# Expert tiles of a mixture-of-experts layer: the last 64 features by the low weights as pairs of 64-row products

## The edit

The low weights by the tail (`w1l` with part 1) are no longer a product on 128 rows for each chunk. For an even chunk the product is on rows 0 to 63, for an odd chunk on rows 64 to 127, issued one behind the other after both chunks' other products. The odd chunks' weights are first copied by ScalarE to a tile of their own (`odd_tail`), for the tile to come, between `affine_rows` and the gelus of the middle pair; the register load of the expert number is moved ahead with it. Each chunk of a pair has a bank of its own for its result, four banks in place of two. The product low by low of the tail falls away.

```diff
--- before.py
+++ after.py
@@ -1381,11 +1381,13 @@
         idg = [sb(f"idg{i}", [P, 2], U32) for i in range(3)]
         eh = [sb(f"eh{i}", [P, 2, T], F16) for i in range(2)]
         el = [sb(f"el{i}", [P, 2, T], F16) for i in range(2)]
+        odd_tail = [sb(f"odd_tail{i}", [P, CH // 2, P], F16) for i in range(2)]
         yo = [sb(f"yo{i}", [P, 2, dim], F32) for i in range(3)]
 
         bank = [ctx.enter_context(nc.psum_tensor(f"f_bank{i}", [P, 512], F32)) for i in range(8)]
         p1, p2, tx, tm, pg, pos = bank[0:2], bank[2:4], bank[4], bank[5], bank[6], bank[7]
         tg = bank[4:6]
+        ep = [bank[0:2], bank[6:8]]
 
         consts = sem("consts")
         first_s = sem("first_s")
@@ -1437,6 +1439,7 @@
         eh_s = sem("eh_s")
         el_s = sem("el_s")
         e1_s = sem("e1_s")
+        odd_s = sem("odd_s")
         ehf_s = sem("ehf_s")
         ehh_s = sem("ehh_s")
         ehl_s = sem("ehl_s")
@@ -1684,19 +1687,27 @@
                 wait(act, e1_s, q + 1)
                 wait(act, ehl_s, q - 2)
                 for c in (2 * pair, 2 * pair + 1):
-                    act.activation(hf[pair][:, c % 2, :], p1[q % 2][:, (c % 2) * T:(c % 2) * T + T], ACT.Gelu,
+                    act.activation(hf[pair][:, c % 2, :], ep[q % 2][c % 2][:, 0:T], ACT.Gelu,
                                    bias=b1c[:, bass.ds(e, 1), c], scale=1.0 / WSCALE).then_inc(ehf_s, 1)
 
+            def odd_tails(i, e):
+                odd = w1l[tail:P, bass.ds(e, 1), 1, :].rearrange("p a (c t x) -> p (a c) t x", t=2, x=P)[:, :, 1, :]
+                act.copy(odd_tail[i % 2][tail:P], odd).then_inc(odd_s, 1)
+
             act.wait_ge(tab_s, TABLES)
+            coming = act.value_load(expert_i[0:1, 0:1], min_val=0, max_val=n_exp - 1)
+            odd_tails(0, coming)
             affine_rows(0)
             for i in range(NT + 1):
                 if i >= 1:
                     expert_hidden(i - 1, 2, e)
                 if i < NT:
-                    e = act.value_load(expert_i[0:1, i:i + 1], min_val=0, max_val=n_exp - 1)
+                    e = coming
                     expert_hidden(i, 0, e)
                     if i + 1 < NT:
                         affine_rows(i + 1)
+                        coming = act.value_load(expert_i[0:1, i + 1:i + 2], min_val=0, max_val=n_exp - 1)
+                        odd_tails(i + 1, coming)
                     expert_hidden(i, 1, e)
 
         @block.vector
@@ -2093,11 +2104,15 @@
                 def weights(w, part):
                     return w[:, bass.ds(e, 1), part, cs].rearrange("p a c -> p (a c)")
 
-                ins = products(pe, p1[q % 2][:, (c % 2) * T:(c % 2) * T + T],
-                               [(weights(w1h, 0), h[:, 0, :]), (weights(w1l, 0), h[:, 0, :]), (weights(w1h, 0), l[:, 0, :]),
-                                (weights(w1h, 1), l[:, 1, :]), (weights(w1l, 1), l[:, 1, :])])
+                for n, (w, part, x) in enumerate(((w1h, 0, h), (w1l, 0, h), (w1h, 0, l), (w1h, 1, l))):
+                    pe.matmul(ep[q % 2][c % 2][:, 0:T], weights(w, part), x[:, part, :], start=(n == 0), stop=False)
                 if c % 2 == 1:
-                    ins.then_inc(e1_s, 1)
+                    wait(pe, odd_s, i + 1)
+                    cs = slice((c - 1) * P, c * P)
+                    pe.matmul(ep[q % 2][0][:, 0:T], w1l[0:tail, bass.ds(e, 1), 1, cs].rearrange("p a c -> p (a c)"),
+                              h[0:tail, 1, :], start=False, stop=True)
+                    pe.matmul(ep[q % 2][1][:, 0:T], odd_tail[i % 2][tail:P, c // 2, :],
+                              h[tail:P, 1, :], start=False, stop=True).then_inc(e1_s, 1)
 
             def expert_second(i, c, e):
                 t, first = c // 3, 2 * (c % 3)
```

## The program it belongs to

```python
xm = _ln(x, ln2_g, ln2_b)
logits = xm @ gate_w.T + gate_b
topv, topi = jax.lax.top_k(logits, TOPK)           # 2 of 4 experts
gates = jax.nn.softmax(topv, axis=-1)
...
for e in range(NEXP):                              # E = 192, HID = 768
    he = jax.nn.gelu(xm @ exp_w1[e] + exp_b1[e], approximate=False)
    oe = he @ exp_w2[e] + exp_b2[e]
    moe_out = moe_out + comb[..., e:e + 1] * oe
return x + moe_out
```

## The kernel as it stood

| | |
|---|---|
| median of 3 runs (lowest, highest) | 3131.01 us (3118.5, 3137.04) |
| profiled execution, its span | 3169.6 us |
| busy, share of the span: PE, PEld, DVE, ACT, POOL | 87%, 67%, 73%, 59%, 53% |
| busy in 2700 to 2800 us (expert stage): PE, PEld, DVE, ACT, POOL | 98.88, 89.71, 78.03, 48.33, 45.90 us |
| granted clock in 2700 to 2800 us | 1.00 |
| starts of successive first products, second products (timeline) | 0.11 us, 0.08 us |
| one product of 49x196 on 49 rows (L836), mean | 254 ns |
| PE waits for DVE f_hl L1934, 2300 to 3150 us | 12.0 us in 41 times |
| ScalarE steps: 128x256 (L1687), 128x392 (L576), mean of one | 472 ns, 591 ns |
| indirect DMA of yo, issue to landing, median | 3.6 us |

### Its profile

One profiled execution on the slowest core, in us unless ns is written; L12 is line 12 of the kernel. 1 busy time (PEld: TensorE's weight loads), 2 busy tenths in 40 slices (PEclk: granted clock), 3 DMA queues, 4 the chain that ended last, 5 costly groups with the idle time before them and its releaser, 6 DMA issues. The chain is left out here.

```text
span 3169.6 us, 95506 instructions
## 1 busy us (share of the span) xinstructions
PE 2756.1 (87%) x31491; PEld 2128.4 (67%) x31491; DVE 2320.9 (73%) x5326; ACT 1878.0 (59%) x3798; POOL 1671.7 (53%) x1957
## 2 busy tenths in 40 slices
PE   4999379998999988989998858988984999999998
PEld 3888345555555555555555538888874888888887
DVE  4888477887878787878787726766655777777776
ACT  3888256676666666666666637666642444444443
POOL 2777325455554666666666441556554444444444
PEclk8999688999999999999999969999986999999999
DMA  5564245667666666677767635444433444444443
GB/s 140 162 188 125 58 111 136 157 151 161 147 153 151 157 165 160 159 170 163 162 162 164 152 81 139 135 128 132 129 107 95 67 67 67 68 67 67 67 67 50
DMA packets 515433, 395.07 MB, mean 125 GB/s; under 512 B 223136, under 2 KB 488386, under 8 KB 515138
## 3 DMA queue, kind: packets, MB, share of 16 engines
q1 hardware_dynamic: 431426, 310.47, 40.2%
q0 software_dynamic: 38496, 46.38, 8.3%
q10 hardware_dynamic: 45216, 34.34, 4.6%
HBM read 232.59 MB, written 155.42 MB: 122 GB/s over the span
## 5 line engine op out<-in xcount | busy, mean ns | idle before, releaser
L701 DVE TENSOR_REDUCE a_mx<-a_mxp 98x4 f32<-98x784 f32 x768 | 747.5, 973 | 278.5 <-PE a_mxp L850 275.3
L540 ACT ACTIVATE a_pt<-a_st 98x784 f32<-98x784 f32 x768 | 633.9, 825 | 364.9 <-PE a_st L836 363.8
L1609 POOL DMA_INDIRECT out_dram<-f_yo,f_idg x202 | 329.8, 1633 | 417.2 <-DVE f_yo L1950 380.7
L481 POOL TENSOR_TENSOR a_cf<-a_ctxs,a_rec 128x1176 f32<-128x1176 f32 x64 | 171.5, 2680 | 456.1 <-DMA a_rec<-a_recip 456.1
L1687 ACT ACTIVATE f_hf<-f_bank,f_b1c 128x256 f32<-128x256 f32 x606 | 253.9, 472 | 236.5 <-PE f_bank L924 236.3
L865 PE MATMUL a_pv<-a_pt,a_vp 98*32 98x196 f32 x6144 | 359.6, 353 | 5.4 <-issue 4.4
L836 PE MATMUL a_st<-a_qst,a_kst 49*128 49x196 f16 x3072 | 268.1, 254 | 78.8 <-DMA a_qst<-a_mrow 54.2
L2112 PE MATMUL f_bank<-f_w2h,f_hh 128*128 x1212 | 298.9, 247 | 14.4 <-DVE f_hl L1934 13.0
L2113 PE MATMUL f_bank<-f_w2h,f_hl 128*128 x1212 | 298.2, 246 | 0.0
L2114 PE MATMUL f_bank<-f_w2l,f_hh 128*128 x1212 | 298.2, 246 | 0.0
L850 PE MATMUL a_mxp<-a_kst,a_qst 48*128 48x196 f16 x3072 | 264.9, 251 | 27.5 <-DVE a_mx L701 22.7
(11 more groups left out here) (324 smaller groups left out, 8367.6 us busy)
## 6 DMA issues: line engine op xcount, KB each, us to landing
a_rec<-a_recip SPq DMA_DIRECT2D x256, 147.0 KB, 4.9
t_rows<-in_x_dram SPq DMA_DIRECT2D x84, 392.0 KB, 5.9
a_qst<-a_qk SPq DMA_DIRECT2D x256, 110.2 KB, 3.1
a_kst<-a_qk SPq DMA_DIRECT2D x256, 110.2 KB, 3.8
f_xg<-f_listed SPq DMA_DIRECT2D x101, 264.0 KB
a_qk<-a_qkh SPq DMA_DIRECT2D x128, 196.0 KB, 3.1
a_qk<-a_qkl SPq DMA_DIRECT2D x128, 98.0 KB, 3.4
a_qk<-a_qkh SPq DMA_DIRECT2D x128, 98.0 KB, 2.5
```

The lines of the kernel that those rows point to most:

```text
L540: act.activation(pt[k % PT][:].rearrange("p j a t -> p j (a t)"), st_ps[0:half_t, :, 0:unit_t], ACT.Exp, scale=sm_scale).then_inc(exp_s, 1)
L701: dve.tensor_reduce(mx[:, a, :, 2 * p:2 * p + 2].rearrange("p q j -> p j q"), mx_ps[0:half_t, :, 0:unit_t].rearrange("p j (q t) -> p j q t ...
L1609: pool.indirect_dma_start(out, bass.IndirectOffsetOnAxis(ap=idg[i % 3][:, t:t + 1], axis=0), yo[i % 3][:, t, :], None, compute_op=ALU.add) ...
```

## Timing with the edit

The edit cost 0.68% of the run time.

| | before | after |
|---|---|---|
| median of 20 runs (lowest, highest) | 3131.18 us (3114.86, 3147.01) | 3146.61 us (3134.81, 3161.89) |
| ratio, 95% interval | | 1.0068, 1.005 to 1.0086 |
| expert stage in the profiled execution, first to last `f_yo` | 712.6 us | 739.4 us |

What follows compares the result with a forecast made beforehand. It took a ring of TensorE, ScalarE and VectorE, closing at f_hl, to bound the expert tiles. With 0 of TensorE's 33 us gained and about 5 us added by copy and register load, it predicted 3136 us, between 3108 and 3166.

Steps and rivals of the forecast that it cites:

- the second likeliest case: Whole kernel: slower by over 0.5%, chance 0.31; within 0.5% had 0.50, faster by over 0.5% had 0.19.
- the ring: Expert stage: transposes, ScalarE's affine step, VectorE up to f_hl and second products wait in turn; tiles start 7.23 us apart.
- two terms: Expert stage: 0 of TensorE's 33 us gained, and about 0.05 us x 101 = 5 us added on ScalarE's side.
- almost all is lost: TensorE, expert stage: almost all of the 33 us saved was expected to become a longer wait at f_hl.
- its three terms: TensorE's unwaiting stream per tile, about 6.87 us: 30 first products at 0.108 us, 38 second at 0.083, transposes 0.46.
- the tile that it read: Expert tile read from the profile before: 7.23 us between tile starts, with TensorE waiting for f_hl until 2705.66.
- the pairs save TensorE 0.33 us a tile: TensorE, expert stage: six products become three overlapping pairs, saving 3 x 0.108 = 0.33 us per tile, 33 us in all.
- the copy just uses up ScalarE's slack: ScalarE, ahead of the middle pair's gelus: a 0.47 us copy fills the time from 2701.43 until VectorE's 2702.00.
- its two steps: ScalarE's 256- and 392-wide steps, from whose pitch the 384-element copy was put at about 0.47 us.
- The register load: ScalarE, ahead of the middle pair's gelus: estimated to add 0 to 0.3 us, whatever it adds lengthening the ring.
- The sum: Whole kernel: 0 of the 33 us gained, plus about 5 us, predicting 3136 us, between 3108 and 3166.

## Review

### Why the prediction was right in its time and wrong in two of its steps

The prediction said 3136 us, between 3108 and 3166, with a change of under 0.5% the likeliest (0.50) and slower by more than that at 0.31; the kernel took 3146.61 us (median of 20 runs, against 3131.18 before), slower by 0.7% (0.5 to 0.86%), so it was the second likeliest case that came. Two things bound a tile there: TensorE's own stream of products, and a ring in which the transposes of the next tile's rows, ScalarE's scaling of them (the affine step), VectorE's splits and TensorE's second products wait for each other. **The cause: the change lengthens both of the things that bound a tile. ScalarE's copy lifts the shortest round of the ring from 6.94 to 7.17 us, and three changes a tile from 128-row products to 64-row ones and back lift TensorE's own stream from about 6.87 to 7.16 us.** With both undone and the rest of the change kept, the kernel took 1.0003 times the time of before (0.998 to 1.0026); with both, 1.0052 (1.0031 to 1.0073) beside it. That the time lies in the range is in part luck: two terms were wrong, and the range of 58 us is nearly three times the effect of about 21 us.

- **That a ring and not TensorE bounds the expert tiles: right, mostly.** The prediction saw that TensorE stands before the third group of second products until VectorE has made `f_hl`, and that nothing on that ring is a first product. With one of five first products left out, 0.65 us a tile less for TensorE, the shortest tile stayed at 6.94 us and the wait at `f_hl` grew from 10.3 to 51.7 us in 600 us of the stage; but 20 of the 65 us did come through (ratio 0.9936, 0.9906 to 0.9966). So "almost all is lost" held for about two thirds of it, 36 to 54 us by the interval. The prediction read the ring from one tile of 7.23 us, and its shortest round is 6.94 us. It put TensorE's stream at 6.87 us, where its three terms add up to 6.85 and the tile that it read, less the 0.34 us that TensorE stood in it, gives 6.90; the stream with the pairs, 7.16 us measured, less the 0.29 us that they cost, gives 6.87.

- **That the pairs save TensorE 0.33 us a tile: wrong, and the sign with it.** The change puts two products of 64 rows, one on either half of the rows, in the place of two of 128. The step took four such products of 49 rows in the attention stage, 0.34 us together, as proof that halves overlap. They do, and here too the two products of a pair start 0.01 us apart. But in attention a half-height product has half-height ones beside it, and here each pair stands between products of 128 rows. The first starts 0.20 us after its neighbour in place of 0.11, and the next full one 0.22 us after the pair. The weights of neither were loaded ahead: the weight loads show 0.21 us without a load before each pair, and loads that start with their own product on either side. One visit, from 128 rows to 64 and back, costs 0.205 us, a pair saves 0.108 us, so three pairs cost 0.29 us a tile. With the six half-height products each by itself, twelve changes of height a tile and not six, the tile took 8.10 us and the kernel 3212.96 us, with no wait for VectorE: just 6.87 + 6 x 0.205. With the two products on 128 rows again, at the same place and behind the same wait for the copy, the distances were the usual 0.11 us. The Trainium skill states on its page "TensorEngine Tiling (Array Packing)", section "Key Properties", that a change of the tiling mode drains TensorE: "Mode switching requires drain". The trace agrees in that time is lost at each change, about 0.10 us into the pair and 0.10 us out of it. Whether the draining or the late weight load takes it, no run tells apart. The price also stood in the trace before, in the attention stage just ahead of such half-height products (timeline of PE):

  ```profile
  998.82 0.25 PE L924 MATMUL a_pr<-a_ph,a_cn 128*98 128x192 f16 x1
  998.90 0.25 PE L924 MATMUL a_pr<-a_pl,a_cn 128*98 128x192 f16 x1
  999.08 0.34 PE L836 MATMUL a_st<-a_qst,a_kst 49*128 49x196 f16 x4
  ```

  Neighbours of 128 rows are 0.08 us apart there, and the first of 49 rows starts 0.18 us behind the last one, 0.10 us late. Nine times in 1000 to 1080 us the distance at this place is the same 0.18 us.

- **That the copy just uses up ScalarE's slack, for 0.05 us a tile: right place, wrong size.** ScalarE now copies the odd chunks' weights between the affine step and the gelus of the middle pair. The prediction set 0.47 us for the copy and 0.57 us of slack between the end of the gelus and VectorE's cast. Neither was quite what counts: the straight line through its two steps, 472 ns for 256 elements and 591 ns for 392, gives 0.58 us for 384, so 0.47 us holds only if the copy overlaps its neighbour as the gelus do. The copy itself took 0.51 us, but the gelus came 0.66 us later against the affine step (1.57 us after its start, and 0.91 before). The activations before had overlapped at their ends by about 0.1 us (two of 0.47 us took 0.84), and behind and ahead of the copy there is no such overlap, 0.02 us of gap at either side. VectorE's cast now waits for the gelus, 2.44 us after the affine step's start, where tiles without the copy have a median of 2.25 (2.31 in the tile that the prediction read, so its slack of 0.57 us was 0.06 us more than usual). With the copy kept and the pair put back on 128 rows, no tile behind the first ones was shorter than 7.17 us, 0.23 us over the ring of before. The register load, for which up to 0.3 us had been set aside, cannot be seen: the gap of 0.02 us ahead of the copy, where it stands, is the same behind the copy, where none stands. No run has it by itself.

- **The sum.** It had 0 us from TensorE and 5 us from the copy. In the traces the stage grew by 26.8 us, in 101 tiles. The price of each half by the clock is small and not well resolved: the copy alone 1.0017 (0.9989 to 1.0044), the pair alone 1.0021 (0.9991 to 1.0051). Neither alone is told apart from zero, so which one is the larger, and whether they more than add, was not settled. By one profile each, the stage took 718.0 us with neither, 724.3 with the pair alone, 734.6 with the copy alone and 739.4 with both, which puts the copy ahead. What is settled is that either alone already lifts the shortest tile to 7.15 to 7.17 us, so undoing one does not bring 6.94 us back. Both terms were too small: the copy's was 0.05 us a tile and came to 0.23 us on the shortest tile, and the pairs' was 0 and came to 0.29 us of TensorE's stream.

- **What the mean has above the floor, the shortest tile.** The median tile before took 7.16 us and one in ten over 7.42; after, one in ten took over 8.06. In the tile of 7.78 us that was followed, VectorE stood 0.50 us for the indirect DMA of the output rows to land, and TensorE 0.53 us for VectorE after that. In 2450 to 3050 us VectorE's waits for this DMA come to 10.4 us in 36 times before and to 11.1 us in 17 after: as much in total, in fewer and longer waits. That longer stream and ring leave less room to catch up is an argument from these rows; it was not tried by itself.

### What to carry to other kernels

An overlap seen between half-height products is worth its price only where several pairs follow each other: count the changes between 128 and 64 rows (here 0.205 us for each visit, against 0.108 us saved by a pair). By these two figures, an estimate that no run tried, two pairs in a row about break even and three gain. Before trusting that a saving on the busiest engine is a gain, leave its work out once: here 65 us less of it gave 20 us (11 to 29). A step put "into the slack" of an engine costs its own time and the overlap that its two neighbours had, so compare the slack with the distance of starts that it makes (0.66 us), not with its duration (0.51 us).

### What the runs showed of the hardware

- Products of 64 and of 128 rows did not follow each other at full pace: the weights of the first one after a change of height were loaded as the product started and not ahead of it, and about 0.10 us was lost each way, at a granted clock of 1.00 (f16, 256 columns).
- A 64x384 f16 copy on ScalarE took 508 ns, with 0.02 us to the steps on either side, while activations that followed each other overlapped by about 0.1 us (two of 472 ns took 0.84 us).
- A register load between two steps of ScalarE added nothing that shows in the timeline: 0.02 us between them with it, and 0.02 us between two steps without it.
